# The last tile's fold ahead of the previous tile's merge, and a semaphore for the last output

## The edit

The fold of tile 7 writes to `last_fold`, columns of `pacc` that tile 6 has used before, in place of `pfold`; it no longer waits for the merge of tile 6, and stands in front of it in GpSimd's order. The last output counts a semaphore of its own, `last_o_ready`, and SyncE still issues the store of tile 6 first. The loops over the tiles 4 to 7 in the programs of TensorE, VectorE, ScalarE and GpSimd are written out with the same calls in the same order, but for this: calls that do nothing for a tile are left out, and two of ScalarE's calls for bank 5, which followed each other, are one, so that its waits stand once.

```diff
+        last_fold = pacc[:, 1, 0:2 * D]
...
+        last_o_ready = sem("last_o_ready")
...
             for j in range(NT):
-                sp.wait_ge(o_ready, j + 1)
+                sp.wait_ge(o_ready if j < NT - 1 else last_o_ready, j % (NT - 1) + 1)
                 sp.dma_start(out[:, j, :], o_sb[:, j, :]).then_inc(out_stored, 16)
...
                 pe.wait_ge(folded, NT)
                 for q in range(2):
-                    mm = nc.tensor.matmul(attn_ps[:, 0:D], ident[:, :], pfold[:, q * D:(q + 1) * D],
+                    mm = nc.tensor.matmul(attn_ps[:, 0:D], ident[:, :], last_fold[:, q * D:(q + 1) * D],
                                           start=False, stop=(last and q == 1))
...
                 nc.vector.tensor_tensor(o_sb[:, NT - 1, :], attn_ps[:, 0:D], acc[:, (NT - 1) % 2, 0, :],
-                                        ALU.add).then_inc(o_ready, 1)
+                                        ALU.add).then_inc(last_o_ready, 1)
...
-            for i in range(4, NT):
-                weigh(i - 3, 5, 2, 3)
-                copy_logits(i - 2)
...
+            weigh(1, 5, 0, 1, 2, 3)
+            copy_logits(2)
...
             def fold(j):
-                if j:
-                    pool.wait_ge(acc_merged, j)
+                a = pacc[:, 0, :]
                 if j < NT - 1:
+                    if j:
+                        pool.wait_ge(acc_merged, j)
                     pool.wait_ge(pairs_added, j + 1)
+                    into = pfold[:, :]
                 else:
                     pool.wait_ge(first_added, j + 1)
-                a = pacc[:, 0, :]
-                nc.gpsimd.tensor_tensor(pfold[:, :], a[:, 0:2 * D], a[:, 2 * D:4 * D], ALU.add).then_inc(folded, 1)
+                    into = last_fold
+                nc.gpsimd.tensor_tensor(into, a[:, 0:2 * D], a[:, 2 * D:4 * D], ALU.add).then_inc(folded, 1)
...
             fold(6)
             add_first(7)
+            fold(7)
             merge(6)
-            fold(7)
```

More of the change, by code:

```diff
@@ L557, in _ @@
             turn_attn(2, 0)
-            for i in range(4, NT):
[L560 to L571, removed]
+            ffn(1, 0, 1)
+            turn_attn(2, 1)
+            ffn(1, 2)
+            scores(4, 0)
+            attend(2)
+            ffn(1, 3, 4)
+            scores(4, 1)
+            ffn(1, 5)
+            turn_xn(2)
+            ffn(1, 6, 7)
+            router(2)
+            turn_attn(3, 0)
+            ffn(2, 0, 1)
+            turn_attn(3, 1)
+            ffn(2, 2)
+            scores(5, 0)
+            attend(3)
+            ffn(2, 3, 4)
+            scores(5, 1)
+            ffn(2, 5)
+            turn_xn(3)
+            ffn(2, 6, 7)
+            router(3)
+            turn_attn(4, 0)
+            ffn(3, 0, 1)
+            turn_attn(4, 1)
+            ffn(3, 2)
+            scores(6, 0)
+            attend(4)
+            ffn(3, 3, 4)
+            scores(6, 1)
+            ffn(3, 5)
+            turn_xn(4)
+            ffn(3, 6, 7)
+            router(4)
+            turn_attn(5, 0)
+            ffn(4, 0, 1)
+            turn_attn(5, 1)
+            ffn(4, 2)
+            scores(7, 0)
+            attend(5)
+            ffn(4, 3, 4)
+            scores(7, 1)
+            ffn(4, 5)
+            turn_xn(5)
+            ffn(4, 6, 7)
+            router(5)
+            turn_attn(6, 0)
             ffn(5, 0, 1)
@@ L841, in _ @@
             weigh(0, 7, 0, 1, 2, 3)
[L843 to L864, removed]
+            sum_of(3)
@@ new lines, in _ @@
+            residual(2)
+            stats_2(2)
+            aggregate_2(2)
+            variance_2(2)
+            sum_inverse(3)
+            weigh(1, 3, 0, 1)
+            shift_2(2)
+            weigh(1, 3, 2, 3)
+            max_of(4)
+            rest_xt(2)
+            shift(4)
+            weigh(1, 6, 0, 1)
+            top_values(2)
+            minus_top(2)
+            weigh(1, 6, 2, 3)
+            top_places(2)
+            weight_scale(2)
+            place_weights(2)
+            weights(2)
@@ new lines, in _ @@
+            weigh(1, 7, 0, 1, 2, 3)
+            sum_of(4)
+            residual(3)
+            stats_2(3)
+            aggregate_2(3)
+            variance_2(3)
+            sum_inverse(4)
+            weigh(2, 3, 0, 1)
+            shift_2(3)
+            weigh(2, 3, 2, 3)
+            max_of(5)
+            rest_xt(3)
+            shift(5)
+            weigh(2, 6, 0, 1)
+            top_values(3)
+            minus_top(3)
+            weigh(2, 6, 2, 3)
+            top_places(3)
+            weight_scale(3)
@@ new lines, in _ @@
+            place_weights(3)
+            weights(3)
+            weigh(2, 7, 0, 1, 2, 3)
+            sum_of(5)
+            residual(4)
+            stats_2(4)
+            aggregate_2(4)
+            variance_2(4)
+            sum_inverse(5)
+            weigh(3, 3, 0, 1)
+            shift_2(4)
+            weigh(3, 3, 2, 3)
+            max_of(6)
+            rest_xt(4)
+            shift(6)
+            weigh(3, 6, 0, 1)
+            top_values(4)
+            minus_top(4)
+            weigh(3, 6, 2, 3)
@@ new lines, in _ @@
+            top_places(4)
+            weight_scale(4)
+            place_weights(4)
+            weights(4)
+            weigh(3, 7, 0, 1, 2, 3)
+            sum_of(6)
+            residual(5)
+            stats_2(5)
+            aggregate_2(5)
+            variance_2(5)
+            sum_inverse(6)
+            weigh(4, 3, 0, 1)
+            shift_2(5)
+            weigh(4, 3, 2, 3)
+            max_of(7)
+            rest_xt(5)
+            shift(7)
+            weigh(4, 6, 0, 1)
+            top_values(5)
@@ L866, in _ @@
+            minus_top(5)
+            weigh(4, 6, 2, 3)
+            top_places(5)
+            weight_scale(5)
+            place_weights(5)
+            weights(5)
+            weigh(4, 7, 0, 1, 2, 3)
             sum_of(7)
@@ L1077, in _ @@
             weigh(1, 4, 2, 3)
-            weigh(1, 5, 0, 1)
-            for i in range(4, NT):
-                weigh(i - 3, 5, 2, 3)
-                copy_logits(i - 2)
[L1083 to L1096, removed]
+            weigh(1, 5, 0, 1, 2, 3)
+            copy_logits(2)
+            copy_attnT(3, 0)
+            router_exp(2)
+            exponentials(4)
+            copy_attnT(3, 1)
+            weigh(2, 0, 0, 1, 2, 3)
+            weigh(2, 1, 0, 1, 2, 3)
+            weigh(2, 2, 0, 1, 2, 3)
+            weigh(2, 4, 0, 1)
+            apply_norm_2(3)
+            weigh(2, 4, 2, 3)
+            copy_xnT(3)
+            weigh(2, 5, 0, 1, 2, 3)
+            copy_logits(3)
+            copy_attnT(4, 0)
+            router_exp(3)
+            exponentials(5)
+            copy_attnT(4, 1)
+            weigh(3, 0, 0, 1, 2, 3)
+            weigh(3, 1, 0, 1, 2, 3)
+            weigh(3, 2, 0, 1, 2, 3)
+            weigh(3, 4, 0, 1)
+            apply_norm_2(4)
+            weigh(3, 4, 2, 3)
+            copy_xnT(4)
+            weigh(3, 5, 0, 1, 2, 3)
+            copy_logits(4)
+            copy_attnT(5, 0)
+            router_exp(4)
+            exponentials(6)
+            copy_attnT(5, 1)
+            weigh(4, 0, 0, 1, 2, 3)
+            weigh(4, 1, 0, 1, 2, 3)
+            weigh(4, 2, 0, 1, 2, 3)
+            weigh(4, 4, 0, 1)
+            apply_norm_2(5)
+            weigh(4, 4, 2, 3)
+            copy_xnT(5)
+            weigh(4, 5, 0, 1, 2, 3)
+            copy_logits(5)
+            copy_attnT(6, 0)
+            router_exp(5)
+            exponentials(7)
+            copy_attnT(6, 1)
+            weigh(5, 0, 0, 1, 2, 3)
+            weigh(5, 2, 0, 1, 2, 3)
+            weigh(5, 4, 0, 1)
+            apply_norm_2(6)
+            weigh(5, 4, 2, 3)
+            copy_xnT(6)
+            weigh(5, 5, 0, 1, 2, 3)
             copy_logits(6)
@@ L1227, in _ @@
             merge(0)
[L1229 to L1237, removed]
+            rstd_2(3)
+            normalise_probs(4)
+            fold(1)
+            add_first(2)
+            add_second(2)
+            add_fifth(2)
+            merge(1)
+            add_pairs(2)
+            rstd_2(4)
+            normalise_probs(5)
+            fold(2)
+            add_first(3)
+            add_second(3)
+            add_fifth(3)
+            merge(2)
+            add_pairs(3)
+            rstd_2(5)
+            normalise_probs(6)
+            fold(3)
+            add_first(4)
+            add_second(4)
+            add_fifth(4)
+            merge(3)
+            add_pairs(4)
+            rstd_2(6)
+            normalise_probs(7)
+            fold(4)
+            add_first(5)
+            add_second(5)
+            merge(4)
+            add_pairs(5)
             rstd_2(7)
```

## The program it belongs to

```python
def _L0_ffn_ref(x, router_w, expert_weights):
    ...
    rw = jax.nn.softmax(logits, axis=-1).reshape(T, E)
    x_flat = x.reshape(T, H)
    vals, idx = jax.lax.top_k(rw, TOP_K)
    w_masked = jnp.zeros_like(rw).at[jnp.arange(T)[:, None], idx].set(vals)

    def body(acc, we):
        w_e, W_e = we
        return (acc + x_flat * w_e[:, None] @ W_e, None)
    out_flat, _ = jax.lax.scan(body, jnp.zeros((T, H), dtype=x.dtype), (w_masked.T, expert_weights))
    return out_flat.reshape(B, S, H)
x = x + _L0_xattn_ref(_layernorm(x, axis=-1), ctx_1024, ...)
x = x + _L0_ffn_ref(_layernorm(x, axis=-1), L0_ffn_router_w, L0_ffn_expert_weights)
```

## The kernel as it stood

| | before |
|---|---|
| median of 3 runs | 113.56 us (113.17 to 113.88) |
| profiled execution | 113.49 us |
| its span in the trace | 111.7 us |
| PE busy | 104.9 us (94%) |
| DVE busy | 93.6 us (84%) |
| ACT busy | 84.6 us (76%) |
| POOL busy | 80.0 us (72%) |

### Profiler output for the unedited kernel

How to read it: one execution, slowest core, us unless ns; L and a number is a source line. 1 busy time by engine, 2 the same in 40 slices (tenths; PEclk the granted TensorE clock), 3 DMA queues, 4 the chain that set the end, 5 groups by cost and what they waited for, 6 DMA issues and landing times.

```text
span 111.7 us, 2455 instructions
## 1 busy us (share of the span) xinstructions
PE 104.9 (94%) x748; PEld 87.9 (79%) x748; DVE 93.6 (84%) x305; ACT 84.6 (76%) x258; POOL 80.0 (72%) x77
## 2 busy tenths in 40 slices
PE   6999999999999999999999999999998699997981
PEld 6988867997689787978888887888877489784871
DVE  0168999998997989899989989998998987999751
ACT  5048656956898899989988998898989494777820
POOL 1000303799579759799989998998999899785980
DMA  1999991000000000000000000001000000100001
GB/s 53 318 308 395 407 420 65 0 0 6 0 3 3 6 0 0 0 0 0 6 23 0 0 29 0 3 0 29 0 0 0 23 0 0 29 6 23 0 14 33
DMA packets 3757, 6.15 MB, mean 55 GB/s; under 512 B 672, under 2 KB 1952, under 8 KB 3744
## 3 DMA queue, kind: packets, MB, share of 16 engines
q1 hardware_dynamic: 3600, 5.74, 14.5%
q10 hardware_dynamic: 144, 0.26, 0.6%
HBM read 5.47 MB, written 0.52 MB: 54 GB/s over the span
## 4 chain that ended last, share of the span: by engine, by line
PE 67%; DVE 16%; POOL 6%; DMA 4%; issue 2%; ACT 2%; POOLq 1%; SPq 1%; ACTq 0%
PE misc_ps L467 12%; PE slot_ps L492 10%; PE slot_ps L494 9%; PE slot_ps L493 9%; PE attn_ps L451 5%; DVE acc L747 4%; DMA wk_sb<-in_wk 4%; PE sim L436 4%; PE sim L437 3%; PE sim L438 3%; DVE prob L644 2%; PE slot_ps L391 2%; PE sim L422 2%; DVE g_lo L766 2%; PE slot_ps L402 2%
## 5 line engine op out<-in xcount | busy, mean ns | idle before, releaser
L993 ACT ACTIVATE abuf_sb<-slot_ps,wt 128x128 f32<-128x128 f32 x148 | 41.5, 383 | 6.4 <-PE slot_ps L494 4.8
L492 PE MATMUL slot_ps<-we_hi,xt_hi 128*128 128x512 f32 x64 | 27.7, 433 | 1.5 <-DVE acc L747 0.9
L747 DVE SCALAR_TENSOR_TENSOR acc<-slot_ps,wt,acc 128x128 f32<-128x128 f32 x92 | 26.5, 342 | 1.2 <-PE slot_ps L494 1.2
L494 PE MATMUL slot_ps<-we_hi,xt_lo 128*128 128x512 f32 x64 | 25.3, 395 | 0.0
L493 PE MATMUL slot_ps<-we_lo,xt_hi 128*128 128x512 f32 x64 | 25.2, 393 | 0.0
L1137 POOL TENSOR_TENSOR prob<-prob,rsum_h 128x1024 f32<-128x1024 f32 (+1 forms) x9 | 15.7, 1750 | 5.2 <-DVE rsum_h L658 5.2
L492 PEld LDWEIGHTS slot_ps<-we_hi,xt_hi 128*128 128x128 f32 x64 | 12.1, 189 | 4.3 <-DVE acc L747 1.5
L467 PEld LDWEIGHTS misc_ps<-u_sb,at 128*128 128x128 f32 x112 | 13.2, 191 | 2.0 <-ACT at L932 1.9
L467 PE MATMUL misc_ps<-u_sb,at 128*128 128x128 f32 x112 | 14.0, 278 | 0.5 <-ACT at L932 0.5
L494 PEld LDWEIGHTS slot_ps<-we_hi,xt_lo 128*128 128x128 f32 x64 | 12.0, 188 | 2.8
L493 PEld LDWEIGHTS slot_ps<-we_lo,xt_hi 128*128 128x128 f32 x64 | 12.1, 190 | 1.5
(11 more groups left out here) (99 smaller groups left out, 202.1 us busy)
## 6 DMA issues: line engine op xcount, KB each, us to landing
we_sb<-in_we SPq DMA_DIRECT2D x4, 512.0 KB, 8.4
wq_sb<-in_wqT SPq DMA_DIRECT2D x2, 256.0 KB, 4.8
x<-in_xT SPq DMA_DIRECT2D x2, 256.0 KB, 7.0
x_in<-in_x SPq DMA_DIRECT2D x2, 256.0 KB, 7.3
wv_sb<-in_wv SPq DMA_DIRECT2D x1, 512.0 KB, 7.6
wo_sb<-in_wo SPq DMA_DIRECT2D x1, 512.0 KB, 8.4
out<-x_in SPq DMA_DIRECT2D x8, 64.0 KB, 1.6
wk_sb<-in_wk ACTq DMA_DIRECT2D x1, 256.0 KB, 3.4
```

The costliest lines, as they stand in the source:

```text
L492: nc.tensor.matmul(o, xt_hi[:, j % 2, :], we_hi[:, w], start=True, stop=False)
L494: nc.tensor.matmul(o, xt_lo[:, j % 2, :], we_hi[:, w], start=False, stop=True).then_inc(ffn_ready, 1)
L747: ins = nc.vector.scalar_tensor_tensor(chain, y, w, before, ALU.mult, ALU.add)
L993: ins = nc.scalar.activation(abuf[n % len(abuf)][:, q * D:(q + 1) * D], bank_of(("F", j, c))[:, q * D:(q + 1) * D], ACT.Copy, scale=wt[:, ...
```

## On the chip

Run time stayed within half a per cent, down by 0.49%.

The changed kernel took 113.29 us (112.72 to 113.96, 20 runs) against 113.85 us of the kernel before (113.17 to 114.32, 20 runs): a ratio of 0.9951, with a 95% interval of 0.9933 to 0.9969. It is 0.56 us faster by the medians.

The account below looks back on a forecast made before the run. A tail only the last tile runs through, with PE waiting for GpSimd's fold, was taken to set the end. Last store about 0.6 us earlier, less 0.1 us for shared DMA engines: 0.5 us less, 113.0 us (112.6 to 113.5).

Parts of the forecast that it names:

- TensorE's wait and its last passes: In the tail: wait of about 0.4 us goes, four passes take 0.5 instead of 0.73 us, last tile 0.65 us earlier.
- The later merge: On GpSimd behind the fold: tile 6's output ready near 108.75 instead of 107.90 us, its store holding SyncE's queue 0.33 us.
- The 0.1 us lost at the two stores: At the last two stores: sharing the DMA engines may cost 0.1 us of the 1.6 us to landing.
- The written-out loops: Ahead of a PE-bound stretch: same work issued but for a repeated wait of ScalarE in each tile; counted as nothing.
- The strongest way to the other side: At the end: back-to-back last stores delay each other by over 0.6 us, tile 6's merge sets the end; about 113.8 us.

## Review

### Why the prediction was right

The main cause of the 0.56 us is that GpSimd's fold of the last tile no longer stands behind the merge of the tile before it, so that TensorE, whose last passes the kernel's last addition needs, no longer waits for it. With everything of the change kept but the fold put back behind the merge, the kernel took 113.63 against 113.91 us, TensorE waited 0.44 us for the fold again, and the tail, counted from the first pass of `sum_bank` on TensorE to the end of the span, took 5.42 us, as in the kernel before; with the fold in front it took 4.85 us. With the fold moved but the loops left as they were, the kernel took 113.04 against 113.91 us, a ratio of 0.9928 (0.9902 to 0.9954).

- **TensorE's wait and its last passes.** The prediction was a last tile complete 0.65 us earlier, from a wait of about 0.4 us that goes and from TensorE's last four passes, which add the fold and were to take 0.5 us in the stream instead of 0.73 us alone. Measured from the first pass of `sum_bank`, it was 0.71 us (3.43 to 2.72), and the passes took 0.46 us. Right.
- **The later merge.** Tile 6's output was to come about 0.85 us later. It came 0.79 us later (1.62 to 2.41), 0.31 us before tile 7's. Its store is first in SyncE's queue and held it for 0.33 us, so tile 7's store was issued 0.09 us after its tile was complete, where it had been 0.03 us before. Right.
- **The 0.1 us lost at the two stores.** The size was nearly right, by luck, because the place was not: the 0.1 us, a guess without a row, was put down to the two stores sharing the DMA engines on their way to landing. In the trace the two transfers do not overlap, with two slices of 0.1 us under a tenth busy between them, and from the last issue's end to the end of the span it took 1.61 us, against 1.63 us before. The loss is 0.16 us from the last tile's end to the end of its issue (0.36 to 0.52): 0.06 us more to the start of the issue and 0.10 us in the issue itself, 0.433 instead of 0.332 us. With the last store issued from ScalarE's idle queue those 0.52 us were 0.38 us; there the span's end came 0.07 us earlier than in the changed kernel, too little to tell from the rounding of the spans. The Trainium skill, "DMA: Bandwidth & Descriptors", section "Issuing engines are not separate DMA queues", says that issuing from another engine saves only the time of the issue; this trace agrees, with 0.14 us saved in the issue and a landing of 1.6 us from either queue.
- **The written-out loops.** They were counted as nothing. The profiles have the same number of instructions on each compute engine before and after (748 matrix products, 305 on VectorE, 258 on ScalarE, 77 on GpSimd). From a group of matrix products near 18 us, ahead of the loops, to the first pass of `sum_bank`, the profiled executions took 88.52 us before, 88.51 us after, and 88.50 us with the fold moved but the loops as before. With the loops and the rest of the change kept and only the fold put back, the ratio was 0.9984 (0.9961 to 1.0007). Right, as far as the times tell: that interval leaves room for 0.4%.
- **The strongest way to the other side** was that the two stores delay each other by more than the 0.6 us gained and the late merge of tile 6 sets the end. The merge does set when the last store is issued, but at a price of 0.16 us and not of 0.6 us. With one more addition of 0.72 us in front of the merge, tile 7 was complete as early as ever, its store waited behind tile 6's and was issued 0.74 us later, and the kernel took 114.10 against 113.91 us, a ratio of 1.0022 (1.0002 to 1.0043): the gain was gone.

The predicted 113.0 us rested on the three times of before then known (113.56 us); over 20 runs the kernel before had 113.85 us. The predicted step of 0.5 us is to be compared with the measured 0.56 us; the predicted 113.0 us is low by 0.29 us because its starting point was.

### What to carry to other kernels

At a kernel's end, look for the work of an earlier tile that stands in front of the last tile's in some engine's order: if nobody waits for it yet, swap the two, and give the last tile its own buffer so that the swap is free of waits. Then see what the displaced work feeds: here the earlier tile's store came to stand directly ahead of the last one, and 0.74 us more in front of it moved the last store by 0.74 us. When the gain is smaller than what one execution differs from the next at its start (0.79 us in the two profiles here), compare tails from a common instruction, not spans.

### What the runs showed that was not expected

VectorE's last addition of two SBUF operands (`join_sums`) took 0.65 us after the change and 0.40 us before. In all six traces it ended 0.14 to 0.15 us after the GpSimd addition that was running when it started, for instance at 108.04 after one that ended at 107.90 before, at 109.06 after one that ended at 108.92 after the change, and with one more addition in front of the merge at 108.28 after one that ended at 108.14. In each of these the GpSimd addition had started first. Both operations read SBUF alone (the tile `psum` in the rows is the SBUF buffer `psum2`). The Trainium skill, "SBUF — State Buffer", section "SBUF: two separate sides", says that of a VectorE operation with two SBUF inputs and a GpSimd operation that reads SBUF, the one that starts first holds a shared port pair for the whole instruction and the other waits. The ends in these traces agree; no run here takes the GpSimd addition away, so the cause is not isolated. Here it costs nothing, since VectorE then waits for TensorE for another 0.42 us. If the pattern holds, a GpSimd operation in that place that ends more than about 0.4 us later would delay the sum that the last addition needs.
